# Spreading an attention row over the partitions by two DMA transfers in place of TensorE transposes

**Profiler page.** One profiled execution on the slowest core, in us unless ns is written; L12 is line 12 of the kernel. 1 busy time (PEld: TensorE's weight loads), 2 busy tenths in 40 slices (PEclk: granted clock), 3 DMA queues, 4 the chain that ended last, 5 costly groups with the idle time before them and its releaser, 6 DMA issues.

```text
span 167.1 us, 2884 instructions; the slowest of 8 cores (165.2 to 167.1 us)
## 1 busy us (share of the span) xinstructions
PE 161.0 (96%) x1081; PEld 145.8 (87%) x1081; DVE 142.1 (85%) x371; ACT 85.5 (51%) x149; POOL 22.2 (13%) x40
## 2 busy tenths in 40 slices
PE   6999999999999999999999999999999999999990
PEld 6998788899988988999889889998898899997770
DVE  1789999699999999999998999979999995339971
ACT  4388819787984514463944233637052455543200
POOL 2202354160040040003000220000003100010000
PEclk9999999999999999999999999999999999999999
DMA  7799500910000040000002000000030000000033
GB/s 134 229 304 305 202 24 10 268 38 6 0 0 4 0 126 0 0 4 2 0 15 115 0 0 0 4 0 0 0 126 6 0 0 4 0 0 0 0 129 126
DMA packets 3325, 9.10 MB, mean 54 GB/s; under 512 B 496, under 2 KB 752, under 8 KB 3312
## 3 DMA queue, kind: packets, MB, share of 16 engines
q1 hardware_dynamic: 3168, 8.91, 17.6%
q10 hardware_dynamic: 144, 0.00, 0.0%
HBM read 6.82 MB, written 2.10 MB: 53 GB/s over the span
## 4 chain that ended last, share of the span: by engine, by line
PE 86%; DVE 9%; issue 1%; ACT 1%; POOL 0%; POOLq 0%
PE bank L259 14%; PE bank L261 14%; PE bank L260 14%; PE bank L1115 12%; PE bank L1274 5%; PE bank L1283 4%; PE bank L1275 4%; PE bank L1241 4%; PE bank L1240 4%; PE bank L1144 2%; PE bank L1133 2%; PE bank L1142 2%; PE bank L1298 2%; DVE y_gram L841 1%; DVE lang_grav L845 1%
## 5 line engine op out<-in xcount | busy, mean ns | idle before, releaser
L259 PE MATMUL bank<-ht_hi,w_lo 128*128 128x256 f32 x120 | 33.9, 282 | 0.0
L260 PE MATMUL bank<-ht_lo,w_hi 128*128 128x256 f32 x120 | 33.3, 277 | 0.0
L261 PE MATMUL bank<-ht_hi,w_hi 128*128 128x256 f32 x120 | 33.3, 277 | 0.0
L259 PEld LDWEIGHTS bank<-ht_hi,w_lo 128*128 128x128 f32 x120 | 22.6, 188 | 0.1
L260 PEld LDWEIGHTS bank<-ht_lo,w_hi 128*128 128x128 f32 x120 | 22.6, 188 | 0.1
L261 PEld LDWEIGHTS bank<-ht_hi,w_hi 128*128 128x128 f32 x120 | 22.5, 188 | 0.0
L541 ACT ACTIVATE z_hi<-bank 128x512 fp32r<-128x512 f32 x16 | 9.4, 588 | 12.0 <-PE bank L261 12.0
L1240 PE MATMUL bank<-z_lo,z_hi 128*128 128x256 f32 x64 | 14.9, 278 | 0.0
L1241 PE MATMUL bank<-z_half,z_hi 128*128 128x256 f32 x64 | 14.9, 278 | 0.0
L254 DVE TENSOR_TENSOR z_lo<-bank,z_hi 128x512 fp32r<-128x512 f32 x16 | 10.9, 683 | 3.1 <-ACT z_hi L541 3.0
L259 PE MATMUL bank<-wvo_hi,ht_lo 128*128 128x512 f32 x32 | 13.5, 422 | 0.0
(11 more groups left out here) (201 smaller groups left out, 412.3 us busy)
## 6 DMA issues: line engine op xcount, KB each, us to landing
xs<-in_x SPq DMA_DIRECT2D x3, 512.0 KB, 6.2
y_gram<-in_w_fold SPq DMA_DIRECT2D x2, 512.0 KB, 7.6
y_gram<-in_w_lang_t SPq DMA_DIRECT2D x2, 512.0 KB, 5.8
out_x<-x SPq DMA_DIRECT2D x2, 512.0 KB, 2.7
out_x<-x SPq DMA_DIRECT2D x3, 256.0 KB, 2.6
xs<-in_x SPq DMA_DIRECT2D x2, 256.0 KB, 2.8
lang_grav<-in_w_fold SPq DMA_DIRECT2D x1, 512.0 KB, 10.0
x<-in_w_fold SPq DMA_DIRECT2D x1, 512.0 KB, 10.8
```

The lines of the kernel that those rows point to most:

```text
L259: nc.tensor.matmul(dst, lhs_lo, rhs_hi, start=(begins and n == 0), stop=False)
L260: nc.tensor.matmul(dst, lhs_hi, rhs_lo, start=False, stop=False)
L261: last = nc.tensor.matmul(dst, lhs_hi, rhs_hi, start=False, stop=(ends and n == len(pairs) - 1))
```

**Starting point.**

| What | Value |
|---|---|
| Time, median of 3 runs | 168.83 us (168.8 to 169.71) |
| The profiled execution's own time | 169.03 us |
| Span of its slowest core | 167.1 us (cores 165.2 to 167.1) |
| Share of TensorE in the chain that ended last | 86% of the span |
| TensorE (PE) busy | 161.0 us, 96% |
| VectorE (DVE) busy | 142.1 us, 85% |
| ScalarE (ACT) busy | 85.5 us, 51% |
| Granted TensorE clock | 0.999 to 1.0 on all cores |
| One attention tile (128 x 512) from SBUF, L933, x12 | 536 to 547 ns, median 542 ns |
| One attention tile from PSUM, L933 in turn 0, x4 | 802 to 808 ns, median 802 ns |
| One shuffle of r (128 x 128), L805, x8 | 299 to 304 ns |
| Copy of r's bank to SBUF in turn 1, L622, x1 | 582 ns |

**Task.**

```python
h = jnp.maximum(_layernorm(x, axis=-1), 0.0)
x = x + _L0_gnn_ref(h, wq, wk, adj, bm)      # the layer below, with x = h and wm = adj
...
q = jnp.einsum('c,bcn->bn', wq, x)
k = jnp.einsum('c,bcn->bn', wk, x)
scores = q[:, None, :] + k[:, :, None]
scores = jnp.where(scores > 0, scores, NEG_SLOPE * scores)
att = jax.nn.softmax(scores, axis=-1)
agg = jnp.einsum('bcn,bmn->bcm', x, att)
out = jnp.einsum('oc,bcm->bom', wm, agg) + bm[None, :, None]
return jax.nn.relu(out)
```

**Change tried.** In turns 1 to 3, r is always made as 128 x 4. SyncE's queue stores it to a line of 512 numbers in DRAM, in the order of the partitions, waits for the store, and loads the line into all 128 partitions of r_rows. The line then holds the four numbers of partition 0, those of partition 1, and so on, so VectorE reads it with a step of four numbers (16 bytes) to have the columns in their order. TensorE's transposes of r, ScalarE's copy and VectorE's shuffles of r are gone from these turns. In turn 1 the attention tiles move on VectorE behind a low part of z and two low parts of a weight product. Turn 0 is as it was.

```diff
+        r_line = nc.dram_tensor("r_line", [P, DT], F32, kind="Internal").ap()
...
             for t in range(TURNS):
...
+                if has_a and t > 0:
+
+                    sp.wait_ge(r_made, a + 1)
+                    sp.dma_start(r_line, att_r[:]).then_inc(r_line_stored, 16)
+                    sp.wait_ge(r_line_stored, 16 * a)
+                    sp.dma_start(r_rows[:], r_line.rearrange("p n -> (p n)").unsqueeze(0).to_broadcast([P, D])).then_inc(
+                        r_rows_loaded, 16)
...
                     act.wait_ge(qk_off_made, a_count)
-                    if a < 2:
-                        nc.scalar.activation(att_r[:], k_pos[:], ACT.Exp, scale=SLOPE - 1.0).then_inc(r_made, 1)
-                    else:
-                        nc.scalar.activation(wide_r[:, :].rearrange("p (g n) -> p g n", n=DT),
-                                             k_pos[:].unsqueeze(1).to_broadcast([P, P // DT, DT]), ACT.Exp,
-                                             scale=SLOPE - 1.0).then_inc(r_made, 1)
+                    nc.scalar.activation(att_r[:], k_pos[:], ACT.Exp, scale=SLOPE - 1.0).then_inc(r_made, 1)
...
                     z_high(0, 1)
                     if t == 1:
-                        rows_copy()
                         fold_high_part((0, 3))
                     z_high(0, 0)
...
-                    elif a > 1:
-                        dve.wait_ge(r_rows_ready, a_count)
-                        shuffle_rows(r_rows, bank[:, r_bank(a), 0:P], r_rows_copied)
-                    if a > 0:
-                        dve.wait_ge(r_rows_copied, a)
+                        dst, rows = att[:, :, :], bank[:, r_bank(a), :]
+                    else:
+                        dve.wait_ge(r_rows_loaded, 16 * a)
+                        dst = att[:, :, :].rearrange("p d (n m) -> p d n m", n=DT)
+                        rows = r_rows[:, :].rearrange("p (m n) -> p n m", n=DT)
                     for d in range(DT):
-                        last = nc.vector.tensor_scalar(att[:, d, :], bank[:, r_bank(a), :] if a == 0 else r_rows[:],
-                                                       att_c[:, d:d + 1], att_a[:, d:d + 1],
+                        last = nc.vector.tensor_scalar(dst[:, d], rows, att_c[:, d:d + 1], att_a[:, d:d + 1],
                                                        ALU.mult, ALU.max)
...
                     z_low(0, 1)
-                    if t == 1:
-                        attention()
-                    elif has_n:
+                    if t > 1 and has_n:
                         norm_stats(n)
                     z_low(0, 0)
                 if t == 1:
                     fold_low_part((0, 3))
+                    attention()
                     norm_stats(n)
...
                     z_product(0, 1, range(DT), True, True)
-                    if t == 1:
-                        spread_r()
                     z_product(0, 0, range(DT), True, True)
...
-                if has_a and t > 1:
-                    spread_r()
...
-                    if has_a:
-                        pe.wait_ge(r_rows_copied, a)
                     for ct in range(CT):
                         y_product(1, ct)
```

More of the change, by code:

```diff
@@ L96, in program @@
         r_rows = sb("r_rows", [P, D])
-        wide_r = sb("wide_r", [P, P])
         wide_cols = sb("wide_cols", [P, P])
@@ L197, in program @@
         r_rows_ready = sem("r_rows_ready")
-        r_rows_copied = sem("r_rows_copied")
+        r_line_stored = sem("r_line_stored")
+        r_rows_loaded = sem("r_rows_loaded")
         att_made = sems("att_made", 2)
@@ L367, in _ @@
             for t in range(TURNS):
-                has_k, has_b, _, has_n = which(t)
-                n, b, k = t + 1, t - 1, t - 2
+                has_k, has_b, has_a, has_n = which(t)
+                n, a, b, k = t + 1, t, t - 1, t - 2
                 if has_b and has_n:
@@ L617, in attention_high @@
                                          ACT.Copy).then_inc(att_hi_made[h], 1)
-                def rows_copy():
-                    act.wait_ge(r_rows_ready, a_count)
-                    nc.scalar.activation(r_rows[:], bank[:, r_bank(a), :], ACT.Copy).then_inc(r_rows_copied, 1)
                 if has_b:
@@ L1363, in spread_r @@
                 def spread_r():
[L1365 to L1371, removed]
+                    pe.wait_ge(r_made, 1)
+                    spread(bank[:, r_bank(a), :], att_r, r_rows_ready)
                 if t == 0:
```

**After the run.** The kernel now needs 8.0% more time.

The changed kernel takes 182.4 us in the median (181.82 us the fastest), where the kernel before took 168.82 us on the same chip. The ratio is 1.0797, with a 95% interval of 1.0763 to 1.0831: 8% slower, about 13.6 us.

The account below looks back on a forecast made before the run. TensorE bounds the kernel, busy 96%, VectorE close. Turn 1: tiles 1.4 us late plus stepped reads 1.0 us, ending about 2.1 us late; 0.2 us returns in turns 2 and 3: +1.9 us, 170.7 us, 8 in 10 within 169.2 to 172.4 us.

Parts of the forecast that it names:

- the round trip of r through DRAM: Turn 1: r made at 38.8 us, r_rows there at 43.8 us, tiles 1.4 us late; hidden in turns 2 and 3.
- two transfers at 2.5 us each: Store and load of r in turn 1: 2.5 us each, an estimate, beside a 4 KB transfer's 2.9 us.
- the sums of attention: Turn 1: sums 2.4 us late; TensorE, which used them 0.29 us after they were done, stalls.
- TensorE's stall: Turn 1: TensorE waits for late attention sums and ends the turn about 2.1 us late.
- the stepped reads: VectorE's four attention tiles in turn 1: 802 ns each instead of 542 ns, 1.0 us more.
- Less work on TensorE: Transposes removed: 0.45 us in turn 1, about 0.1 us each in turns 2 and 3, together 0.65 us.
- VectorE's chain in turn 1: Turn 1: VectorE almost tied with TensorE; what is added lies on its path, tiles ending 1.4 us late before stepped reads.
- The rival on the other side: Free stepped reads, early transfers, turn 1's stall lost in later slack: 168.2 us; faster by over 0.5% had chance 0.07.

**Why the prediction was wrong.**

The forecast was 170.7 us (169.2 to 172.4 us); the kernel took 182.4 us. The direction was right. One term was far too small, the round trip of r through DRAM, and one of its consequences was missing. What was forecast is nearly the time of a kernel that does not wait for r: without that wait it took 170.24 us.

**The step that failed: two transfers at 2.5 us each.** I put r_rows in place 5.0 us after r was made: a little late in turn 1, and hidden in turns 2 and 3. In the trace the store takes 2.1 to 3.1 us and the load behind it 5.6 to 6.2 us, so that the tiles begin 8.4 to 9.0 us after the store's issue. The room, from r to the point where VectorE needs the row, is 4.7 to 5.0 us: with the store left out and a line of x loaded instead, the load, 3.6 us, was hidden in every turn on the slowest core, and the kernel took 170.29 us. Past the room VectorE pays in full, in turns 2 and 3 as in turn 1: it stands still for 3.6, 3.9 and 3.7 us ahead of its tiles. TensorE, which has other products to do meanwhile, stands for 3.5, 1.1 and 2.4 us. I had it stand at the sums of attention; it stood before that, at the first message product, for the high parts of the tiles.

My 2.5 us was guessed from a lone transfer of 4 KB, which landed in 2.9 us, and I priced the second transfer, which moves 256 KB, like the first. The trace before had loads of 256 KB at 2.8, 5.5 and 6.1 us: with 2.5 us for the store they give a round trip of 5.3 to 8.6 us (an estimate), above the room in each case. In the changed kernel no other transfer of the core was under way, and the load was slow since it read the line that was just written: with a line of x read instead behind the same store, the load landed in 3.1 to 4.3 us (medians of the eight cores, where the changed kernel has 4.3 to 5.8 us) and the kernel took 175.39 us; with the line of r read one turn after it was written, the load took 3.2 to 4.3 us and the kernel 169.81, 170.41 and 172.67 us. Why a line just written is slow to read stays open.

**The main cause** of the 13.6 us is therefore the wait for the round trip through DRAM. With r_rows loaded a turn ahead from a line of x, so that nobody waits for it, while the store and the load, the stepped reads and the new order of turn 1 stay, the kernel took 170.24 us: 12.2 of the 13.6 us are the wait and what follows from it.

**What I left out: the clock.** I priced TensorE's stall by its length alone. In the changed kernel TensorE stands still for 6.9 us in total ahead of its message products. Behind the stall of 3.5 us in turn 1 the granted clock is 0.50 from 52 to 56 us (1.2 of 2.4 GHz), and successive message products start 0.43 us apart in place of 0.23 us; behind the 2.2 us in turn 3 it is 0.57 on average from 128.5 to 132.5 us. Behind the wait of 1.06 us in turn 2 it does not fall. TensorE's busy time grew by 5.8 us although it does less; by its mean clock of 0.972 over the span of 180.0 us, some 5 us of that is the clock (an estimate). Stall and busy time, 6.9 + 5.8 = 12.7 us, are nearly the 12.9 us by which the span grew. Where the wait was taken away the mean clock was 0.998 or more on every core. The length of a wait alone does not tell whether the clock falls: on a core of the kernel that reads without a step it stayed at 1.00 behind a wait of 3.02 us, and on one of the kernel that loads another line behind the store it fell to 0.50 behind a wait of 1.69 us.

**What held.** Less work on TensorE was worth little: with the wait gone TensorE was busy for 160.2 us, where it was 161.0 us before. (I had said that TensorE waits only once before the change; it waits a second time, for 0.2 us, which alters no term.) VectorE's chain in turn 1 was tight: with the wait gone TensorE still stood 1.0 us for the sums of attention there, and the kernel was 1.4 us slower than before: stepped reads and new order, less what the transposes gave back. The stepped reads I had put at 802 ns a tile, from the same operation on PSUM; they took 735 ns against 542 ns, 0.8 us for four where I had 1.0 us. That this came near was luck, as the row was of another memory read without a step. The Trainium skill, "SBUF — State Buffer", Specifications (TRN2), says that SBUF has lines of 16 bytes, of which an access wants at least two hits for full bandwidth. A step of 16 bytes has one by that page, and the trace agrees with 735 against 542 ns. How much of the 1.4 us is the step and how much the order was not run apart: reading without a step, with the wait still there, gave 182.0 us, no clear difference, as the transfers landed later in that run.

**The rival on the other side**, that the stall would vanish in later slack and leave the 0.65 us of the transposes as a gain, did not come: even without any wait for r the kernel was not faster than before.

**What to carry to other kernels.**

A store to DRAM that is read straight back cost more here than two lone transfers, 8.4 to 9.0 us: price it as a chain of two landings, the second with its own number and from a row of its own size, and compare their sum with the room that the consuming engine has between making the data and needing it. Inside that room it cost next to nothing, as 3.6 us did in a room of 4.7 us. Beyond it VectorE stood still for the whole excess (3.6 to 3.9 us a turn) and TensorE for what its other work did not cover (1.1 to 3.5 us), and behind the longer of these stalls the granted clock fell and charged for it again.

The Trainium skill, "DMA: Bandwidth & Descriptors", Rules for kernel authors, advises to issue a transfer early and to wait for it late. The trace agrees as far as it goes: the run that loaded the row a turn ahead took 170.24 us against 182.4 us.

In this kernel r exists too late for such a load, and six transposes, some 0.65 us of a full TensorE by my estimate, were the cheaper way.

**What the runs showed of the hardware.**

- Reading a 2 KB line into 128 partitions right after it was written took 4.3 to 5.8 us (medians of the eight cores; 4.7 to 6.9 us in the run that reads without a step); the same read of a line not just written took 3.1 to 4.3 us at the same place behind the same store. Issued a turn ahead, with other transfers under way, such a read of a line not just written took 4.4 to 6.5 us as well.
- One line spread over 128 partitions was no slower than 128 lines of their own: 3.1 to 4.3 us against 3.0 to 4.7 us behind the same store.
- A store of 2 KB in 128 pieces took 2.1 to 3.1 us on the slowest core, as long as one of 256 KB (2.4 us for out_x).
- On the slowest core the granted clock stayed at full speed behind a wait of 1.06 us, and fell to half speed behind waits of 3.5 and 2.2 us, where TensorE had begun to work again at full speed; on another core it was at half speed as soon as work began again, behind a wait of 4.6 us. Elsewhere it stayed at full speed behind 3.02 us and fell behind 1.69 us.
